# A mixture of eight experts in plain fp32 instead of fp32r halves

## The chip, the cores and the metric

One Trainium2 chip, one of its cores. The metric is the device time of the whole kernel in microseconds. TensorE (PE) does the matrix products, VectorE (DVE), ScalarE (ACT) and GpSimd (POOL) the rest, and DMA queues move data; SP is the sync engine that issues most of the DMAs.

## The reference

The kernel computes one graph layer on 1250 rows of 512 features: a graph convolution and a mixing layer, both added to the input, and on the result an attention layer with eight heads and a mixture of eight experts. The change touches only the mixture. In the reference:

```python
x = _layernorm(x + sa, g1, beta1)
t = x.reshape(-1, D)                       # 1250 x 512
idx = jnp.argmax(t @ Wg + bg, axis=-1)     # one expert of 8 for each row
h = jax.nn.gelu(jnp.einsum('td,edh->teh', t, W1) + b1, approximate=False)   # 512 -> 256
y = jnp.einsum('teh,ehd->ted', h, W2) + b2                                  # 256 -> 512
moe = jnp.einsum('ted,te->td', y, jax.nn.one_hot(idx, E))
return _layernorm(x + moe, g2, beta2)
```

The router's argmax needs products of nearly fp32 exactness ahead of it. The kernel computes only the chosen expert of each row.

## The kernel before

**Exact products out of fp32r.** Most products split each operand into a part that fp32r holds (a ScalarE or GpSimd copy, `_h`) and the rest (a subtraction, `_l`), and add up three products: h x h, h x l, l x h.

**Stages.** Graph convolution, mixing layer, projections q, k, v; then 80 units of attention (8 heads of 10 row tiles); then the tail that matters here:

- Output projection W_O (`project`, L985), 12 products of 512 columns for each of ten tiles, and the row of its bias (L987, 16 rows deep: 8 rows of high halves, 8 of low ones). The first six tiles are begun early (`project_early`). DVE adds the residual (L1734), takes the moments (L1335, L1336), turns variances into roots (L1362 to L1365, with a square root by ScalarE) and normalises (L1387, L1389) into `tok`.
- Router: PE transposes `tok` (L1035) and forms the logits in plain fp32 with 8 columns (L1022). DVE does some 30 small steps: argmax, ranks within experts, and 17 blocks of 128 places, each of one expert. `token_i` says which row stands at which place, and three words hold the expert of each block (3 bits each), read into registers (`value_load`, L1059).
- SP stores `tok` to DRAM; GpSimd gathers the rows of each block with indirect DMAs, `token_gather` (L669) and `residual_gather` (L677).
- 17 expert blocks. PE: `block_columns` (four transposes, L1068), `up` (a bias product with b1, 16 rows deep, L1077, and 12 fp32r products of 256 columns with the tokens stationary and the weights of the expert moving, L1081), `hidden_columns` (two transposes of the gelu's output, L1090), `down` (a bias product with b2, L1098, and 6 products of 512 columns, L1102). ScalarE: the high parts (L1279, L1291) and gelu (L1285); DVE: the low parts (L1827, L1832), `block_sum` (L1838, L1840, L1841), roots for groups of blocks, `block_final` (L1846, L1848). GpSimd scatters the finished block (L684) and gathers the next ones.

PE's order is: columns n+2, up n+1, hidden columns n, down n-1. DVE runs one or two `block_final` behind each sum, and has a list of waiting ones that is emptied at the end.

**The experts.** Eight loads of 1 MB. `expert_hi` (ScalarE, L1161, 128 x 2048) copies the high halves, and `expert_lo` subtracts: expert 4 and then 5, 7, 3 by GpSimd (L637), 0, 1, 2, 6 by DVE (L1756: one ahead of the logits' use, three behind `block_is`). They lie in the place of `act_h` and later tensors, so the last four are loaded only once the projection is done (`s_sa`). `block_bias` (L1272, ScalarE) spreads the one-hot of each block's expert over 128 columns, for the bias products.

Of the kernel before, what the change touches and what calls it, by code (L numbers as in the profile page):

```python
# [26 lines left out]
P = 128  # L27
# [19 lines left out]
EXPERT = 2 * KC * D  # L47
# [12 lines left out]
def gps_layer(nc, x, src, dst, w_all, w_experts, mix_bq, mix_bv, mix_rows, ffn_bq, ffn_bk,  # L60
              ffn_rows, wg, bg, b1, b2, out):
    ctx = ExitStack()
    with ctx:
# [31 lines left out]
        wo_h = place("wo_h", [P, KC, D], F32R, r_w + 22272)  # L95
# [40 lines left out]
        bias_raw = place("bias_raw", [2 * NE, HID + 2 * D], F32, r_w + 22272)  # L136
        res_stage = place("res_stage", [P, 2, D], F32, r_w + 27392)
        b2_hl = place("b2_hl", [2 * NE, D], F32R, r_rows)
        bo_hl = place("bo_hl", [2 * NE, D], F32R, r_rows + 2048)
        experts = place("experts", [P, NE * EXPERT], F32R, r_act)  # L140
        expert_raw = [place("expert_raw%d" % e, [P, EXPERT // 2], F32, r_act + e * EXPERT * 4 + EXPERT * 2) for e in range(NE)]
        tok = place("tok", [P, T, D], F32, r_p + 16384)
        tok_t = place("tok_t", [P, 2, D], F32, r_stage)
        xt_h = place("xt_h", [P, 2, D], F32R, r_stage)
        xt_l = place("xt_l", [P, 2, D], F32R, r_stage + 4096)
        hidt_h = place("hidt_h", [P, 2, HID], F32R, r_rows + 4096)
        hidt_l = place("hidt_l", [P, 2, HID], F32R, r_rows + 6144)
# [3 lines left out]
        b1_hl = place("b1_hl", [2 * NE, HID], F32R, at[0])  # L151
# [43 lines left out]
        hid = routed("hid", [P, 2, HID], F32)  # L195
        later = o
# [7 lines left out]
        o = later  # L204
        block_bias = routed("block_bias", [2 * NE, NB, P], F32R)
# [27 lines left out]
        block_is = routed("block_is", [2 * NE, NB], F32)  # L233
# [6 lines left out]
        half_no = small("half_no", [2 * NE, 3], F32)  # L240
# [109 lines left out]
        rank_bank, count_bank, token_bank = slot["N0"], slot["N1"], w_banks[3]  # L350
        xt_bank = [slot["W0"][:, 0:512], slot["W1"][:, 0:512]]
        up_bank = [slot["N0"], slot["N1"]]
        hidt_bank = [slot["W0"][:, 1024:1280], slot["W1"][:, 1024:1280]]
# [51 lines left out]
        s_eh, s_el, s_elp = sem("expert_hi"), sem("expert_lo_by_vector"), sem("expert_lo_by_gpsimd")  # L405
# [6 lines left out]
        s_xt, s_xth, s_xtl = sem("block_columns"), sem("block_columns_hi"), sem("block_columns_lo")  # L412
        s_up, s_gelu, s_ht = sem("up_done"), sem("gelu"), sem("hidden_columns")
        s_hth, s_htl = sem("hidden_columns_hi"), sem("hidden_columns_lo")
# [14 lines left out]
        EARLY, MIDDLE, LATE = [4], [5, 7, 3], [0, 1, 2, 6]  # L429
        BY_POOL = EARLY + MIDDLE  # L430

        def expert_part(e, part):
            o_ = e * EXPERT + part * EXPERT // 2
            return experts[:, o_:o_ + EXPERT // 2]

# [13 lines left out]
        def _(sp):  # L449
# [52 lines left out]
            for h in range(1, NH):  # L502
# [3 lines left out]
                if h == 2:  # L506
                    sp.wait_ge(s_rawclear, 1)
                    for half in range(2):
                        r = slice(half * NE, (half + 1) * NE)
                        sp.dma_start(bias_raw[r, 0:HID], b1).then_inc(s_braw, 16)  # L510
                        sp.dma_start(bias_raw[r, HID:HID + D], b2).then_inc(s_braw, 16)
                        sp.dma_start(bias_raw[half * NE:half * NE + 1, HID + D:], ffn_rows[1:2, :]).then_inc(s_braw, 16)
# [10 lines left out]
            def load_expert(e):  # L523
                sp.dma_start(expert_raw[e][:, :], w_experts[e]).then_inc(s_raw[e], 16)
# [9 lines left out]
            for e in MIDDLE:  # L534
                if e == 3:
                    sp.wait_ge(s_ctx, NH)
                load_expert(e)
            sp.wait_ge(s_sa, T)
# [10 lines left out]
        def _(pool):  # L549
# [25 lines left out]
            def biases_and_residuals():  # L575
# [3 lines left out]
                pool.wait_ge(s_braw, 96)  # L579
                o_ = 0  # L580
                for i, part in enumerate((b1_hl, b2_hl, bo_hl)):
                    w = HID if i == 0 else D
                    raw = bias_raw[:, o_:o_ + w]
                    o_ += w
# [77 lines left out]
            for n, e in enumerate(BY_POOL[1:]):  # L662
                expert_lo(e, 2 + n)
# [1259 lines left out]
```

## Time and profile before

| | us |
|---|---|
| median of 3 runs | 1137.19 (1136.93 to 1141.64) |
| profiled execution | 1133.89 |
| its span | 1132.1 |
| PE busy | 1012.8 (89%), 4922 products |
| PE weight loads | 735.0 (65%) |
| DVE busy | 776.8 (69%) |
| ACT busy | 367.4 (32%) |
| POOL busy | 207.8 (18%) |
| chain that ended last | PE 67%, DVE 21%, ACT 7%, issue 3%, DMA 1% |

The page cuts the span in 40 slices of 28.3 us. PE's busy tenths, and the granted clock in tenths, are near 9 nearly everywhere; the slice that begins at 991 us has PE at 4, and the clock is at 8, 5, 7 in the three slices from 962 to 1047. The tail from 950 us is some 16% of the span. Times in the rows below are in us from the span's start; a PE instruction's own duration contains some 0.15 us of pipeline, so that the distance from one start to the next is the better price.

### The profile page before, as it was taken

How to read it: one execution, taken by the hardware profiler on the slowest of the kernel's cores; microseconds unless marked ns; L12 is line 12 of the kernel's file. 1: busy time of each engine (PE TensorE's matmuls, PEld its weight loads, DVE VectorE, ACT ScalarE, POOL GpSimd, SP SyncE). 2: the span in 40 equal slices, each digit the busy share in tenths (PEclk: the TensorE clock that was granted, in tenths of full speed). 3: DMA queues.
4: the chain of work that ended last, by engine and by line, in shares of the span. 5: the costliest groups of instructions: out<-in, count | busy, mean ns of one | idle time of the engine just before them, and what ended most of it. 6: DMA issues, size and time to landing. Idle time of an engine off the chain costs nothing.

```text
span 1132.1 us, 13962 instructions
## 1 busy us (share of the span) xinstructions
PE 1012.8 (89%) x4922; PEld 735.0 (65%) x4922; DVE 776.8 (69%) x1401; ACT 367.4 (32%) x370; POOL 207.8 (18%) x157
## 2 busy tenths in 40 slices
PE   2969999999999998998999999999999899848992
PEld 1735655558888865886676766766676666646771
DVE  7467778783147576325788788888778755973897
ACT  2210111111112203211265556555465665322220
POOL 4420000001300060031073000000002014117452
PEclk9989999999899998999999999999999989857997
DMA  6200000000200022488113211202020022426240
GB/s 227 75 37 1 1 1 1 0 1 1 75 1 1 1 75 93 138 257 243 44 49 117 70 37 34 70 1 70 1 70 38 1 91 112 159 80 177 91 123 18
DMA packets 24316, 75.84 MB, mean 67 GB/s; under 512 B 5091, under 2 KB 5107, under 8 KB 21956
## 3 DMA queue, kind: packets, MB, share of 16 engines
q1 hardware_dynamic: 20180, 63.59, 17.9%
q0 software_dynamic: 4080, 11.48, 3.4%
q8 instruction: 38, 0.62, 0.2%
q14 instruction: 18, 0.15, 0.0%
HBM read 54.32 MB, written 22.62 MB: 68 GB/s over the span
## 4 chain that ended last, share of the span: by engine, by line
PE 67%; DVE 21%; ACT 7%; issue 3%; DMA 1%; DVEq 0%; SPq 0%; POOLq 0%; POOL 0%; ACTq 0%
PE W L797 10%; PE N L727 9%; PE W L738 8%; PE W L954 7%; PE W L856 6%; DVE piece_max L1637 5%; PE N L813 4%; DVE pr_l L1720 3%; PE W L934 3%; PE W L933 3%; ACT pr L1229 3%; ACT pr_h L1231 3%; PE N L902 2%; PE W L727 2%; PE N L1081 2%
## 5 line engine op out<-in xcount | busy, mean ns | idle before, releaser
L1637 DVE TENSOR_REDUCE piece_max<-N 128x1 f32<-128x512 f32 (+2 forms) x240 | 134.2, 588 | 39.1 <-PE N L903 38.1
L1720 DVE TENSOR_TENSOR pr_l<-pr,pr_h 128x1250 fp32r<-128x1250 f32 x80 | 120.1, 1501 | 37.7 <-ACT pr_h L1231 37.4
L1229 ACT ACTIVATE pr<-W 128x1250 f32<-128x1250 f32 x80 | 97.3, 1216 | 140.1 <-PE W L934 140.0
L1471 DVE TENSOR_SCALAR hot_src<-iota,edge_t 125x1280 bf16<-125x1280 f16 x177 | 101.0, 571 | 36.4 <-PE W L797 19.3
L797 PE MATMUL W<-hot_src,hot_dst 125*128 125x512 bf16 x531 | 112.2, 354 | 8.6 <-DVE hot_dst L1473 8.6
L1231 ACT ACTIVATE pr_h<-pr 128x1250 fp32r<-128x1250 f32 x80 | 99.9, 1249 | 2.5
L797 PEld LDWEIGHTS W<-hot_src,hot_dst 125*128 125x128 bf16 x531 | 40.6, 99 | 76.7 <-DVE hot_dst L1473 50.6
L613 POOL CAST w_h<-stage 128x2048 fp32r<-128x2048 f32 x8 | 15.3, 1918 | 332.1 <-PE N L727 227.8
L856 PE MATMUL W<-act_h,big 128*128 128x512 f32 (+3 forms) x240 | 64.5, 355 | 1.0 <-DVE big L1322 0.9
L902 PE MATMUL N<-big 128*128 128x512 f32 (+1 forms) x150 | 56.7, 378 | 9.0 <-DVE piece_max L1637 8.5
L954 PE MATMUL W<-pr_l,val_h 128*96 128x512 f32 (+2 forms) x240 | 61.2, 364 | 0.3
L954 PE MATMUL W<-pr_h,val_l 128*64 128x512 f32 (+2 forms) x240 | 61.3, 364 | 0.0
L954 PE MATMUL W<-pr_h,val_h 128*96 128x512 f32 (+2 forms) x240 | 60.5, 360 | 0.6 <-ACT pr_h L1231 0.6
L933 PE MATMUL W<-big 128*128 128x512 f32 (+1 forms) x150 | 54.8, 365 | 0.1
L903 PE MATMUL N<-big 128*128 128x512 f32 (+1 forms) x150 | 53.0, 356 | 0.0
L934 PE MATMUL W<-big 128*128 128x512 f32 (+1 forms) x150 | 52.4, 364 | 0.0
L1174 ACT ACTIVATE counts<-W 128x1282 f32<-128x1282 f32 x10 | 12.5, 1246 | 108.4 <-PE W L800 108.4
L954 PEld LDWEIGHTS W<-pr_h,val_h 128*96 128x96 f32 (+1 forms) x240 | 38.1, 163 | 14.7 <-ACT pr_h L1231 0.9
L856 PEld LDWEIGHTS W<-act_h,big 128*128 128x128 f32 (+1 forms) x240 | 42.1, 186 | 8.5 <-DVE big L1322 1.4
L954 PEld LDWEIGHTS W<-pr_l,val_h 128*96 128x96 f32 (+1 forms) x240 | 35.4, 164 | 15.3 <-DVE pr_l L1720 2.1
L1473 DVE TENSOR_SCALAR hot_dst<-iota,edge_t 125x128 bf16<-125x128 f16 x177 | 44.2, 250 | 0.0
L902 PEld LDWEIGHTS N<-big 128*128 128x128 f32 (+1 forms) x150 | 27.7, 185 | 23.1 <-DVE piece_max L1637 17.1
(370 smaller groups left out, 2281.2 us busy)
## 6 DMA issues: line engine op xcount, KB each, us to landing
stage<-in_w_all SPq DMA_DIRECT2D x10, 1024.0 KB, 4.8
qk_dram<-big SPq DMA_DIRECT2D x32, 320.0 KB, 4.4
expert_raw<-in_w_experts SPq DMA_DIRECT2D x8, 1024.0 KB, 6.1
big<-qk_dram SPq DMA_DIRECT2D x20, 320.0 KB, 7.9
stack_x<-qk_dram SPq DMA_DIRECT2D x12, 320.0 KB, 7.8
big<-qk_dram SPq DMA_DIRECT2D x5, 640.0 KB, 4.8
acc<-in_x SPq DMA_DIRECT2D x9, 256.0 KB, 4.3
x_dram<-acc SPq DMA_DIRECT2D x9, 256.0 KB
```

The lines of the kernel that those rows point to most:

```text
L727: last = pe.matmul(out_ap, a[:, k, sl], w[:, k, :], start=start and i == 0, stop=stop and i == len(steps) - 1)
L738: last = pe.matmul(out_t[:, c0:c1], w[:, k, m], a[:, k, c0:c1], start=i == 0, stop=i == len(steps) - 1)
L797: last = pe.matmul(o_[:, c0:c1], hot_dst[0:CE, b, :], hot_src[0:CE, b, c0:c1], start=False, stop=True, skip_group_check=True)
L856: last = pe.matmul(o_[0:rows(t), c0:c1], big[:, a + k, cols(t)], b[:, k, c0:c1], start=i == 0, stop=i == len(steps) - 1)
L902: pe.matmul(o_[0:rows(t), 0:c1 - c0], st[:, Q1, cols(t)], st[:, K1, c0:c1], start=True, stop=False)
L933: pe.matmul(o_[0:rows(t), c0:c1], st[:, K1, cols(t)], st[:, Q1, c0:c1], start=True, stop=False)
L954: last = pe.matmul(o_[0:DH if a is val_l else DH + ZR, c0:c1], a[0:r, t, h, :], b[0:r, i % 2, c0:c1], start=t == 0 and n == 0, stop=t == T ...
L1229: act.activation(pr[0:r, i % 2, 0:N], o_[0:r, 0:N], ACT.Exp).then_inc(drained["W0"], 1)
L1231: act.activation(pr_h[0:r, i % 2, 0:N], pr[0:r, i % 2, 0:N], ACT.Copy).then_inc(s_phi, 1)
L1471: dve.tensor_scalar(hot_src[0:CE, b, 0:NP], iota16[0:CE, :], edge_t[:, 0, bass.ds(c + b, 1)], None, ALU.is_equal)
L1637: dve.tensor_reduce(piece_max[0:r, t, c:c + 1], o_[0:r, 0:min(c1, N) - c0], AX.X, ALU.max) \
L1720: dve.tensor_tensor(pr_l[0:r, i % 2, 0:N], pr[0:r, i % 2, 0:N], pr_h[0:r, i % 2, 0:N].bitcast(F32), ALU.subtract).then_inc(s_plo, 1)
```

## The change

The experts stay as they are loaded, fp32, 2048 values per partition each, and nothing is split: `expert_hi` and `expert_lo` go, on all three engines, and so do `block_columns_hi/lo` and `hidden_columns_hi/lo`. The weights lie in the place of the attention's stacks and probabilities (`r_b`, 64 KB), so that all eight are loaded behind the last head, ahead of the end of the projection. `up` turns round: the weights are stationary and the tokens move, so that its output has the hidden values in partitions and `down` can use the gelu's output without a transpose. The stationary weights are read from a fixed address: ScalarE copies the 1024 columns of W1 of the block's expert into one of two places, `up_w`. The bias b1 is now a column for each block (two small products by PE ahead of the blocks, `up_bias`) that gelu adds. The row biases `b2_hl` and `bo_hl` are padded with zeros to 128 rows, and `block_bias` with them. PE's order becomes columns n+2, up n+1, down n.

```diff
-EXPERT = 2 * KC * D
+EXPERT = KC * HID + 2 * D
-        experts = place("experts", [P, NE * EXPERT], F32R, r_act)
+        experts = place("experts", [P, NE * EXPERT], F32, r_b)
+        up_w = place("up_w", [P, 2, KC * HID], F32, r_act)
+        hid_t = place("hid_t", [P, 2, 2, P], F32, r_act + 8192)
+        block_bias = place("block_bias", [P, NB, P], F32R, r_act + 10240)
...
-        EARLY, MIDDLE, LATE = [4], [5, 7, 3], [0, 1, 2, 6]
+        EARLY, MIDDLE, LATE = [3, 4], [5, 6], [0, 1, 2, 7]
+        def expert_of(eng):
+            words = [eng.value_load(word_i[0:1, i:i + 1], min_val=0, max_val=8 ** 7 - 1) for i in range(3)]
+            return [((words[n // 7] >> (3 * (n % 7))) & (NE - 1)) * EXPERT for n in range(NB)]
...
-            sp.wait_ge(s_sa, T)
+            sp.wait_ge(s_ctx, NH)
             for e in LATE:
                 load_expert(e)
...
+                pool.memset(b2_hl[:, :].bitcast(F32), 0.0).then_inc(s_bias, 1)
+                pool.memset(bo_hl[:, :].bitcast(F32), 0.0).then_inc(s_bias, 1)
...
-            def expert_lo(e, n):
-                pool.wait_ge(s_eh, n)
-                pool.tensor_tensor(expert_part(e, 1), expert_raw[e][:, :],
-                                   expert_part(e, 0).bitcast(F32), ALU.subtract).then_inc(s_elp, 1)
...
-                    last = pe.matmul(o_[0:rows(t), :], ones[0:2 * NE, 0:rows(t)].bitcast(F32R), bo_hl[:, :], start=False,
+                    last = pe.matmul(o_[0:rows(t), :], ones[:, 0:rows(t)].bitcast(F32R), bo_hl[:, :], start=False,
...
+            for j in range(2):
+                last = pe.matmul(bias_bank[:, j * NB:(j + 1) * NB], b1_f[:, j * P:(j + 1) * P], block_is[0:NE, :],
+                                 start=True, stop=True)
+            last.then_inc(s_upbias, 1)
...
             def up(n):
-                pe.wait_ge(s_xtl, n + 1)
+                pe.wait_ge(s_xtc, n + 1)
+                pe.wait_ge(s_upw, n + 1)
...
-                pe.matmul(o_, block_bias[:, n, :], b1_hl[:, :], start=True, stop=False)
-                for k in range(KC):
-                    for i, (a, part) in enumerate(((xt_h, 0), (xt_h, 1), (xt_l, 0))):
-                        w = where[n] + (part * EXPERT // 2 + k * HID)
-                        last = pe.matmul(o_, a[:, n % 2, k * P:(k + 1) * P], experts[:, bass.ds(w, HID)], start=False,
-                                         stop=k == KC - 1 and i == 2)
+                for j in range(2):
+                    for k in range(KC):
+                        last = pe.matmul(up_bank[n % 2][:, j * P:(j + 1) * P],
+                                         up_w[:, n % 2, k * HID + j * P:k * HID + (j + 1) * P],
+                                         xt[:, n % 2, k * P:(k + 1) * P], start=k == 0, stop=k == KC - 1)
...
             def down(n):
...
                 for j in range(2):
-                    for i, (a, part) in enumerate(((hidt_h, 0), (hidt_h, 1), (hidt_l, 0))):
-                        w = where[n] + (part * EXPERT // 2 + KC * HID + j * D)
-                        last = pe.matmul(o_, a[:, n % 2, j * P:(j + 1) * P], experts[:, bass.ds(w, D)], start=False,
-                                         stop=j == 1 and i == 2)
+                    last = pe.matmul(o_, hid_t[:, n % 2, j, :], experts[:, bass.ds(where[n] + (KC * HID + j * D), D)],
+                                     start=False, stop=j == 1)
...
+            where = expert_of(act)
+            def up_weights(n):
+                if n >= 2:
+                    act.wait_ge(s_up, n - 1)
+                act.activation(up_w[:, n % 2, :], experts[:, bass.ds(act.snap(where[n]), KC * HID)], ACT.Copy).then_inc(s_upw, 1)
...
+                for j in range(2):
+                    last = act.activation(hid_t[:, n % 2, j, :], up_bank[n % 2][:, j * P:(j + 1) * P], ACT.Gelu,
+                                          bias=up_bias[:, j, n:n + 1])
...
+            up_weights(0)
+            up_weights(1)
+            act.wait_ge(s_upbias, 1)
+            act.activation(up_bias[:, :, :].rearrange("p j n -> p (j n)"), bias_bank[:, 0:2 * NB], ACT.Copy).then_inc(s_upbias_c, 1)
             act.wait_ge(s_blockis, 1)
-            act.activation(block_bias[:, :, :], block_is[:, :].unsqueeze(2).to_broadcast([2 * NE, NB, P]), ACT.Copy) \
+            act.activation(block_bias[:, :, :], block_is[:, :].unsqueeze(2).to_broadcast([P, NB, P]), ACT.Copy) \
                .then_inc(s_sel, 1)
+            block_columns_out(0)
+            block_columns_out(1)
...
             for n in range(NB):
                 if n + 2 < NB:
-                    block_columns_hi(n + 2)
+                    block_columns_out(n + 2)
+                    up_weights(n + 2)
                 if n + 1 < NB:
                     gelu(n + 1)
-                hidden_columns_hi(n)
...
-            expert_lo(0)
...
-            for n in range(1, len(LATE)):
-                expert_lo(n)
...
             for n in range(NB):
-                if n + 2 < NB:
-                    block_columns_lo(n + 2)
-                hidden_columns_lo(n)
-                if n:
-                    block_sum(n - 1)
+                block_sum(n)
...
-                for _ in range(2 if len(waiting) > 4 else 1):
+                for _ in range(2 if n >= 11 else 1):
                     if waiting:
                         block_final(waiting.pop(0))
-            for n in waiting:
-                block_final(n)
-            block_sum(NB - 1)
-            scaled_roots(*GROUPS[-1])
-            block_final(NB - 1)
```

## Rows read from the trace of the kernel before

**Rows 1.** Chain of waits, 944 to 1027 us (start us, us, what)

```profile
950.86 4.89 DVE act_l L1691
...
966.26 4.56 DVE rs L1365
```

**Rows 2.** Windows: us, busy us of PE, weight load, DVE, ACT, POOL, clock, DMA

```profile
944.00:955.00 11.00, 11.00 (x47) 8.16 (x45) 7.16 (x5) 7.60 (x9) 10.05 (x2) 1.00 0.27 101
...
990.00:1003.00 13.00, 12.61 (x65) 12.52 (x64) 7.75 (x15) 6.48 (x7) 0.00 (x0) 0.50 0.51 191
...
1024.00:1031.00 7.00, 6.61 (x26) 5.25 (x26) 1.38 (x2) 3.07 (x5) 5.17 (x7) 0.50 0.66 198
...
1034.00:1110.00 76.00, 70.98 (x394) 54.33 (x392) 62.29 (x143) 18.92 (x47) 36.66 (x35) 1.00 0.39 118
```

**Rows 3.** Timeline of DVE (start us, us, engine, line, operation)

```profile
927.62 1.45 DVE L1691 TENSOR_TENSOR act_l<-context_f,act_h 64x1250 fp32r<-64x1250 f32 x1
...
984.01 0.16 DVE L1365 SCALAR_TENSOR_TENSOR rs<-nr,rs 128x4 f32<-128x4 f32 x1
```

**Rows 4.** Timeline of POOL, 940 to 1003 us

```profile
944.37 10.05 POOL L637 TENSOR_TENSOR experts<-expert_raw,experts 128x2048 fp32r<-128x2048 f32 x2 [4.43 <-ACT experts L1161]
...
966.20 4.59 POOL L637 TENSOR_TENSOR experts<-expert_raw,experts 128x2048 fp32r<-128x2048 f32 x1 [11.78 <-ACT experts L1161]
```

**Rows 5.** Timeline of all engines, 1013 to 1026 us

```profile
1013.59 6.67 DVE L1756 TENSOR_TENSOR experts<-expert_raw,experts 128x2048 fp32r<-128x2048 f32 x3
...
1013.71 2.02 ACT L1272 ACTIVATE block_bias<-block_is 16x2176 fp32r<-16x2176 f32 x1 [11.65 <-DVE block_is L1821]
...
1014.06 7.38 POOL L669 DMA_INDIRECT tok<-tok_dram,token_i  x1 [43.27 <-DVE target_i L1816]
...
1021.74 1.03 POOL L669 DMA_INDIRECT tok<-tok_dram,token_i  x1 [0.30 <-issue]
...
1023.87 1.11 PE L1068 MATMUL W<-ident,tok 128*128 128x128 f32 x4 [11.89 <-DMA tok<-tok_dram,token_i]
```

**Rows 6.** Source view of L1059, TensorE's register loads (ns min/median/max, first and last start)

```profile
L1059 PEldq TENSOR_LOAD <-word_i x3: 299/301/306, 1013.6 to 1014.9; - x3
```

**Rows 7.** Timeline of PE over one expert block

```profile
1043.40 0.38 PE L1077 MATMUL N<-b_hl,block_bias 16*128 16x256 f32 x1
...
1043.71 0.51 PE L1081 MATMUL N<-experts,xt_h 128*128 x2
...
1045.25 0.38 PE L1090 MATMUL W<-ident,hid 128*128 128x128 f32 x2
...
1045.56 0.49 PE L1098 MATMUL W<-b_hl,block_bias 16*128 16x512 f32 x1
...
1045.98 0.73 PE L1102 MATMUL W<-experts,hidt_h 128*128 x2
...
1047.49 0.60 PE L1068 MATMUL W<-ident,tok 128*128 128x128 f32 x4
...
1048.02 0.38 PE L1077 MATMUL N<-b_hl,block_bias 16*128 16x256 f32 x1
```

**Rows 8.** Timeline of PE around fp32 products, 47 to 50 and 977 to 983 us

```profile
47.99 0.71 PE L778 MATMUL W<-diag,ones 80*10 80x320 f32 x2
...
48.63 0.50 PE L727 MATMUL N<-w_h,act_h 128*128 128x512 f32 x1
...
978.52 1.06 PE L1022 MATMUL W<-wg_f,tok_t 128*128 128x8 f32 x8 [0.25 <-ACT tok_t L1251]
```

**Rows 9.** Lines by form, 1043 to 1133 us (busy us, mean ns, idle before)

```profile
L1827 DVE TENSOR_TENSOR xt_l<-W,xt_h 128x512 fp32r<-128x512 f32 x12 | 8.2, 685 | 0.1
...
L1279 ACT ACTIVATE xt_h<-W 128x512 fp32r<-128x512 f32 x12 | 7.2, 597 | 24.2 <-PE W L1068 24.2
```

**Rows 10.** Timeline of all engines, 1110 to 1132 us

```profile
1112.74 0.39 PE L1102 MATMUL W<-experts,hidt_l 128*128 x1
...
1120.78 0.68 DVE L1838 TENSOR_TENSOR tok<-W,tok 128x512 f32<-128x512 f32 x1
```

More of the change, by code:

```diff
@@ L523, in load_expert @@
             def load_expert(e):
-                sp.dma_start(expert_raw[e][:, :], w_experts[e]).then_inc(s_raw[e], 16)
+                sp.dma_start(experts[:, e * EXPERT:(e + 1) * EXPERT], w_experts[e]).then_inc(s_raw[e], 16)
             sp.wait_ge(s_ctx, 6)
@@ L1058, in _ @@
             pe.wait_ge(s_expert, 1)
-            words = [pe.value_load(word_i[0:1, i:i + 1], min_val=0, max_val=8 ** 7 - 1) for i in range(3)]
-            where = [((words[n // 7] >> (3 * (n % 7))) & (NE - 1)) * EXPERT for n in range(NB)]
+            where = expert_of(pe)
+            pe.wait_ge(s_blockis, 1)
+            pe.wait_ge(s_braw, 80)
+            for j in range(2):
+                last = pe.matmul(bias_bank[:, j * NB:(j + 1) * NB], b1_f[:, j * P:(j + 1) * P], block_is[0:NE, :],
+                                 start=True, stop=True)
+            last.then_inc(s_upbias, 1)
             def block_columns(n):
@@ L1071, in up, with down @@
             def up(n):
[L1072 to L1073 removed]
+                pe.wait_ge(s_xtc, n + 1)
+                pe.wait_ge(s_upw, n + 1)
                 if n >= 2:
                     pe.wait_ge(s_gelu, n - 1)
[L1076 to L1082 removed]
+                for j in range(2):
[3 more added lines that the diff above has]
+                                         xt[:, n % 2, k * P:(k + 1) * P], start=k == 0, stop=k == KC - 1)
                 last.then_inc(s_up, 1)
[L1085 removed]
+            def down(n):
+                where[n] = pe.snap(where[n])
                 pe.wait_ge(s_gelu, n + 1)
[L1087 to L1094 removed]
                 if n >= 2:
@@ L1107, in _ @@
             block_columns(1)
+            for e in range(NE):
+                pe.wait_ge(s_raw[e], 16)
+            up(0)
             pe.wait_ge(s_sel, 1)
-            pe.wait_ge(s_elp, len(BY_POOL))
-            pe.wait_ge(s_el, len(LATE))
-            up(0)
             for n in range(NB):
@@ L1116, in _ @@
                     up(n + 1)
-                hidden_columns(n)
-                if n:
-                    down(n - 1)
-            down(NB - 1)
+                down(n)
         @block.scalar
@@ L1261, in _ @@
             sqrt_of_variance(*TOKEN_GROUPS[0])
-            expert_hi(MIDDLE[2])
             for t in range(T):
@@ L1268, in _, with block_columns_out @@
                     sqrt_of_variance(*TOKEN_GROUPS[2])
-                if t in (3, 4, 6, 9):
-                    expert_hi(LATE[(3, 4, 6, 9).index(t)])
-            act.wait_ge(s_blockis, 1)
-            act.activation(block_bias[:, :, :], block_is[:, :].unsqueeze(2).to_broadcast([2 * NE, NB, P]), ACT.Copy) \
-               .then_inc(s_sel, 1)
-            def block_columns_hi(n):
+            act.wait_ge(s_expert, 1)
+            where = expert_of(act)
+            act.wait_ge(s_sa, T)
+            for e in range(NE):
+                act.wait_ge(s_raw[e], 16)
+            def block_columns_out(n):
                 act.wait_ge(s_xt, n + 1)
@@ L1820, in _ @@
             dve.tensor_copy(word_i[:, :], word[:, :]).then_inc(s_expert, 1)
[L1821 to L1833 removed]
+            dve.tensor_scalar(block_is[:, :], expert_f[:, :], half_no[:, 2:3], None, ALU.is_equal).then_inc(s_blockis, 1)
             def block_sum(n):
```

127 lines of the change are left out of this document (35 added, 92 removed).

## The prediction

> **What bounds the kernel now.** I read the chain of waits first. Up to about 950 us the change touches nothing that stands on it, so the sum is made over the last 180 us. In that stretch the chain names two DVE instructions that are far too long for what they do: act_l L1691 with 4.89 us and rs L1365, four numbers per partition, with 4.56 us [rows 1]. The same lines take 1.45 us and 0.16 us elsewhere [rows 3]. Over both lies a GpSimd subtraction of expert weights, L637: two of them from 944.37 for 10.05 us, one from 966.20 for 4.59 us [rows 4]. L1365 ends at 970.81, L637 at 970.79. So a DVE instruction waits until the GpSimd one is over. The mirror image stands at the token gathers: DVE runs three expert subtractions (L1756) from 1013.59 to 1020.26; GpSimd's first gather starts at 1014.06 and takes 7.38 us, to 1021.44, where the next takes 1.03 us [rows 5]. TensorE has nothing to do until that gather lands, and starts at 1023.87 [rows 5].
>
> Then come 17 expert blocks. The windows view shows TensorE at its low level of 1.2 GHz (clock 0.50) in 1024 to 1031 and at 2.4 GHz (1.00) from 1034 to 1110, with PE busy 70.98 of 76 us and DVE 62.29 [rows 2]. One undisturbed block is 1043.40 to 1048.02, 4.62 us, and in it TensorE has no gap [rows 7]. At the end DVE is behind: the last down product starts its last instructions at 1112.74 and ends about 0.4 later, at 1113.1, but its sum starts only at 1120.78 [rows 10]. From that sum to the end of the span (1132.1) are 11.3 us: sum, root, final, store. So three things bound this tail in turn: stalls between DVE and GpSimd, TensorE's block, DVE's backlog.
>
> **The change part by part.** (1) *The hi/lo split of the experts goes.* Off GpSimd: four L637. That frees L1365: 4.56 less 0.16 is 4.4 us, and DVE alone is on the chain there, so I take all of it. L1691 gets 3.4 us shorter, but PE was busy 11.00 of the 11.00 us to 955 with its early projections [rows 2], so only what PE then waits counts; between 0 and 3.4 I take 0.4. What is late next is the router's logits: from 990 PE is busy 12.61 of 13 us at clock 0.50 [rows 2], bound by itself, and I let it shift as it is. If the shorter stalls kept its clock up it would be about 4 us better; the gaps ahead of it remain, so I count nothing. Off ScalarE eight copies of 2048 columns go, which were hidden behind PE. Sum so far: -4.8 us.
>
> (2) *The start of the expert stage* (times of the old trace, before that shift). Without L1756 the first gather takes 1.03 instead of 7.38 us: tokens at 1023.87 - 6.35 = 1017.5. But ScalarE is now late: after the expert words it loads three registers, two copies of 1024 weights, the bias columns, block_bias (2.02 us [rows 5], still 2176 columns on 128 instead of 16 partitions) and then the token columns. PE's three loads run from 1013.6, the last starts at 1014.9 [rows 6] and ends about 0.6 later, so 2 us; I take the same for ScalarE, done at 1015.6, plus 0.6 for ten waits and the address. The weight copy has no row; 512 columns take 0.597 us [rows 9] and the 2176 of block_bias 2.02 us, between them 1.05. So 1016.2 + 2 x 1.05 + 0.25 + 2.02 + 0.6 = 1021.2. up(0) starts at about 1021.3; before, it started behind the second set of token columns, at about 1026.5 (PE from 1023.87, the second gather 1.33 us behind the first, 1.11 us of transposes and a change of row count [rows 5]). Gain 5.2 us, of the 6.35 that the gather gives. The two b1 products (K = 8, 17 columns, between 0.2 and 2 us) are behind PE's own register loads at 1015.6 and ahead of ScalarE's need at 1018.3; cover 1.7 us.
>
> (3) *A block on TensorE.* What goes: the b1 product (1043.40 to 1043.71, 0.31 us, with a change of row count ahead of it), 12 products of 256 columns (to 1045.25, 1.54), two transposes (to 1045.56, 0.31), 6 products of 512 (1045.98 to 1047.49, 1.51); the b2 product costs 0.42 (1045.56 to 1045.98) with 16 rows, the four transposes 0.53 [rows 7]. What comes is plain fp32. Its price: the ranges product of 320 columns is two instructions, and the next begins 0.64 us later [rows 8]: 0.27 each, that is 640 column times at 2.4 GHz each, plus about 0.1 for the change of tile size; so four column times per column, in two instructions. Down: two products of 512 are 4 x 0.43 = 1.72 us. Up: eight of 128 are 16 instructions of 0.107 us streaming each; whether the weight load hides is the question. Eight fp32 instructions of 8 columns, nothing but load, take 1.06 us, at most 0.13 each [rows 8]; twelve fp32r of 256 columns, the same 0.107 us of streaming and as many weights, take 0.128 each, load included [rows 7]. So load and stream overlap: 16 x 0.12 = 1.92, bounds 16 x 0.107 = 1.7 and 16 x 0.24 = 3.8. The b2 product with 128 rows no longer changes the row count: between the 0.25 of a down product (1.51/6) and 0.42, taken 0.25; four transposes 0.45. Sum 1.92 + 1.72 + 0.25 + 0.45 = 4.34, with 0.05 for changes of kind 4.4 us, against 4.62. The trace agrees with one rule that speaks against this step, and the sum contains it already. The Trainium skill, page "FP8 and Floating Point Precision", section TensorE Precision Notes, says that true FP32 takes four passes through the array; three reduced ones were taken before, so by that rule the products alone get a third dearer, and only the vanished bias and transposes pay for it.
>
> (4) *ScalarE and DVE in a block.* ScalarE: 0.6 + 1.05 + two gelus of 128 columns (0.2 to 0.4 each) = 2.3 us, under 4.4. Its order (token columns n+2, weights n+2, gelu n+1) delays no one: the weights wait for up(n), which is done a whole down product earlier; gelu n is done long before down(n), which comes 2.4 us of PE work after up(n). DVE loses xt_l (0.685 us [rows 9]) and the half-size hidt_l, about 1.05 us of 62.29/76 x 4.62 = 3.8 us per block: 2.75 us, under 4.4. In the last six blocks two finals come per block, plus roots: DVE then gets up to 5 us late, less than the two blocks that down(n) leaves it, and is about 0.5 us late for the last sum. The backlog of 1120.78 - 1113.1 = 7.7 us is gone.
>
> (5) *Others.* The expert loads move earlier on SP's queue, ahead of the token stores; their 8 MB are the same, and their readers are later than before. Two GpSimd memsets (0.2 to 1.2 us) lie in the attention stage, where only the output projection 350 us later needs them. bo's product with 128 rows saves up to 0.3 us per tile of PE, where DVE is the bound: 0.
>
> **The sum.** From up(0) at 1021.3: 17 x (1.92 + 1.72 + 0.25) + 15 x 0.45 + 17 x 0.05 = 73.7 us at full clock. The low level lasts from PE's start to 1031 or more [rows 2], over 7 us; here dense work at half clock is 5 to 9.5 us, costing 2.5 to 4.8, taken 4. PE's end 1099.0, sum(16) at 1099.6, end 1099.6 + 11.3 - 4.8 = 1106.1, against 1132.1: -26 us. The profiled execution took 1133.89 us (span and 1.8 around it), which gives 1107.9; the median of the three runs is 1137.19, 3.3 us above it, which gives 1111.2. I say 1110.
>
> **Rivals.** *A, the first gather stays slow* (20%): 7.38 us may be the price of a first gather and not of DVE. For it: the six later microseconds have no second example. Against it: it ends 1.18 us after DVE's last subtraction, a gather's own length. Then tokens come at 1023.9 and up(0) at 1025.6, +4.3: 1114. The Trainium skill, page "SBUF — State Buffer", section Who interferes with whom, has a VectorE instruction with two SBUF inputs block a GpSimd one that reads SBUF, but infers that a tensor_tensor leaves descriptor generation alone; by the second half this rival holds, by the first my forecast. *B, logits at the full clock* (7%): 1106. *C, a wait in the block loop* (10%), ScalarE's copy or the gelu coming late: for it, three engines hand over in each block; against it, 2.3 of 4.4 us. With 5 us a block, +10: 1120. *D, the other side* (5%): fp32 weight loads are not hidden, 0.11 us for each of the 20 product instructions of a block, 2.2 x 17 = 37 us: 1147, slower than before. It breaks even at 27/340 = 0.08 us per instruction. Against it: the 0.128 of rows 7. For it: no fp32 product of 128 columns is in the trace. *The forecast itself* 58%, 1102 to 1116.
>
> **How the numbers follow.** 1110 is the likeliest case. The range takes in B, A, C in part and the bounds of clock and start: 1100 to 1122. Faster by over 0.5% (about what a measurement of this kernel can tell from no change), below 1131.5: the forecast, A, B, C and mild forms of D, 93%; within 0.5% 3%; slower 4%.
>
> **What would show it.** No DVE instruction of 4 us near 966; the first gather at about 1 us; up(0) 10 us earlier than before; blocks of 4.4 us with 16 up instructions 0.12 us apart and 4 down instructions 0.43 apart; PE without waits for ScalarE; the last sum within 1 us of PE's end. It is wrong if the up instructions are 0.2 apart, if L669 still takes 7 us, or if a block's gap is before up on ScalarE's weights.

## The result and the profile after

The changed kernel takes 1107.04 us (median of 4 runs, 1105.66 to 1109.6), the kernel before beside it 1137.06 us (4 runs, 1135.01 to 1141.64): ratio 0.9733, 95% interval 0.9698 to 0.9768, faster by 30 us. Measured once more later, beside other executions of the kernel before, the same kernel gave 1108.26 us against 1132.66 (ratio 0.9778), faster by 24.4 us: the medians of the kernel before differ by some 4 us from one measurement to the next. The profiled execution took 1107.64 us with a span of 1105.9 (before: 1133.89 and 1132.1). The head of the page, and what its engines did:

```profile
span 1105.9 us, 13769 instructions
...
PE 999.7 (90%) x4909; PEld 727.7 (66%) x4909; DVE 744.1 (67%) x1363; ACT 367.7 (33%) x380; POOL 180.0 (16%) x151
```

TensorE is busy 13 us less, DVE 33, GpSimd 28; ScalarE as long as before (the weights' copies have taken the place of the high halves). The busy times don't say where the 26.2 us of span went. The two traces laid beside each other at the same events do (start, us from the span's start):

| event | before | after | shift | gained on the way | forecast |
|---|---|---|---|---|---|
| first sum of the output projection (DVE) | 957.22 | 953.86 | -3.4 | -3.4 | -0.4 |
| last logits (PE) | 1002.30 | 994.55 | -7.8 | -4.4 | -4.4 |
| word of experts (DVE) | 1013.38 | 1005.51 | -7.9 | -0.1 | 0 |
| up(0), its first product (PE) | 1026.49 | 1013.03 | -13.5 | -5.6 | -5.2 |
| last block's sum (DVE) | 1120.78 | 1094.56 | -26.2 | -12.8 | -16.0 |
| end of the span | 1132.1 | 1105.9 | -26.2 | 0 | 0 |

*The start of the expert stage.* The timeline of all engines after, where [rows 5] stand for before:

```profile
1006.19 1.27 POOL L652 DMA_INDIRECT tok<-tok_dram,token_i  x1 [68.90 <-DVE target_i L1785]
...
1008.30 2.00 ACT L1249 ACTIVATE up_w<-experts 128x1024 f32 x2 [15.80 <-issue]
...
1009.93 1.11 PE L1056 MATMUL W<-ident,tok 128*128 128x128 f32 x4 [1.19 <-DMA tok<-tok_dram,token_i]
...
1010.21 0.18 ACT L1263 ACTIVATE up_bias<-W 128x34 f32<-128x34 f32 x1
1010.29 2.00 ACT L1265 ACTIVATE block_bias<-block_is 128x2176 fp32r<-128x2176 f32 x1
...
1011.35 1.11 PE L1056 MATMUL W<-ident,tok 128*128 128x128 f32 x4 [0.31 <-DMA tok<-tok_dram,token_i]
...
1012.20 1.07 ACT L1244 ACTIVATE xt<-W 128x512 f32<-128x512 f32 x2
...
1013.03 1.84 PE L1066 MATMUL N<-xt,up_w 128*128 128x128 f32 x7 [0.57 <-ACT xt L1244]
```

The first gather takes 1.27 us and not 7.38. TensorE has both sets of token columns by 1012.5 and then waits for ScalarE, which copies weights, up_bias and block_bias first: the order of the forecast's list, each item within 0.2 us of its price.

*A block.* The chain of waits after, in place of the timeline in [rows 7]: start, us, engine and line; every piece begins where the one before it ends.

```profile
1043.16 1.79 PE N L1066 x16
1044.94 0.23 PE W L1077
1045.17 1.72 PE W L1079 x4
1046.89 0.44 PE W L1056 x4
1047.33 1.79 PE N L1066 x16
```

From 1043.16 to 1047.33 are 4.17 us, against 4.62. The 16 instructions of `up` are 1.79/16 = 0.112 us apart, the four of `down` 0.43. The windows (as [rows 2]) show TensorE without a gap, and the low level in the stretch ahead:

```profile
974.00:1018.00 44.00, 28.13 (x148) 26.83 (x149) 22.13 (x66) 10.36 (x15) 9.37 (x9) 0.50 0.27 85
1022.00:1066.00 44.00, 44.00 (x271) 33.48 (x270) 31.70 (x70) 23.37 (x43) 26.25 (x26) 1.00 0.50 140
```

*The end.* From 1067.78, the twelfth block's sum, on the chain is on DVE (its longer pieces; L1795 is the block's sum, L1803 and L1805 a final):

```profile
1066.03 1.73 PE W L1079 x4
1067.78 0.70 DVE tok L1795
...
1071.70 0.76 DVE tok L1803
1072.48 0.75 DVE acc L1805
...
1074.68 0.61 DVE tok L1795
...
1079.32 0.61 DVE tok L1795
...
1086.15 0.61 DVE tok L1795
...
1087.73 0.70 DVE tok L1795
...
1094.63 0.61 DVE tok L1795
```

Six sums from 1067.78 to 1094.63 are 26.9 us; TensorE would need 5 x 4.17 less the two blocks without token columns, 20.0. It even waits for DVE ahead of its last product:

```profile
1082.12 1.88 PE L1079 MATMUL W<-experts,hid_t 128*128 x4
1086.90 0.77 PE L1077 MATMUL W<-b_hl,block_bias 128*128 128x512 f32 x1 [2.90 <-DVE tok L1795]
```

and behind these 2.9 us of idleness the clock is at its low level: the four instructions of the last `down` take 3.25 us instead of 1.88. DVE's backlog was cut from 7.7 us before to some 4 us (the last product ends at 1090.7), and not to 0.5; and TensorE's own end is already late by the wait and the low level.

### The profile page after: what moved, and what is told of

Read it like the earlier page. It is cut to its first block, busy times and chain, and to the rows that moved or that the text cites. A ratio compares the mean times of both kernels' runs of the same rounds, so it can differ in the third digit from the quotient of the medians.

```text
span 1105.9 us, 13769 instructions
## 1 busy us (share of the span) xinstructions
PE 999.7 (90%) x4909; PEld 727.7 (66%) x4909; DVE 744.1 (67%) x1363; ACT 367.7 (33%) x380; POOL 180.0 (16%) x151
## 4 chain that ended last, share of the span: by engine, by line
PE 69%; DVE 20%; ACT 7%; issue 2%; DMA 0%; DVEq 0%; ACTq 0%; POOLq 0%; SPq 0%
PE W L780 10%; PE N L710 9%; PE W L721 8%; PE W L937 7%; PE W L839 6%; DVE piece_max L1612 5%; PE N L796 4%; DVE pr_l L1695 3%; PE W L917 3%; PE W L916 3%; PE N L885 3%; ACT pr L1199 3%; ACT pr_h L1201 3%; PE N L1066 2%; PE W L710 2%
## 5 line engine op out<-in xcount | busy, mean ns | idle before, releaser
L1695 DVE TENSOR_TENSOR pr_l<-pr,pr_h 128x1250 fp32r<-128x1250 f32 x80 | 122.8, 1534 | 37.2 <-ACT pr_h L1201 36.8
```

The lines of the kernel that those rows point to most:

```text
L1695: dve.tensor_tensor(pr_l[0:r, i % 2, 0:N], pr[0:r, i % 2, 0:N], pr_h[0:r, i % 2, 0:N].bitcast(F32), ALU.subtract).then_inc(s_plo, 1)
```

## The experiments

All ratios are to the kernel before, run beside them. The point where a kernel stands when the attention ends differs from run to run, so the parts below are compared by stretches of the traces: from the first projection sum to the word of experts, from there to up(0), from up(0) to the last sum, and from the word to the end of the span. From up(0) to the last sum the three traces of kernels with the split (before and the first two runs) take 94.3, 92.8 and 93.2 us, and the two of the kernel after 81.5 and 81.7, so a stretch of the old kind is known to about 1.5 us.

**Which half of the split cost what: GpSimd's.** In the kernel before, three of GpSimd's subtractions are replaced by memsets of the same tile, so that the low halves of experts 5, 7 and 3 are zero; nothing else changes.

```diff
-                expert_lo(e, 2 + n)
+                pool.wait_ge(s_eh, 2 + n)
+                pool.memset(expert_part(e, 1).bitcast(F32), 0.0).then_inc(s_elp, 1)
```

> The kernel before, in which GpSimd clears the low halves of experts 5, 7 and 3 with a memset instead of subtracting (so the low parts of three experts are left out of the products). Theory (a DVE instruction with two SBUF inputs waits while a GpSimd instruction reads SBUF): the memset reads nothing, so L1365 takes 0.16 us instead of 4.55 and L1691 1.45 instead of 4.88; the logits end 4.8 us earlier, and the kernel is 4.8 us faster than before (ratio 0.996). Rival 1 (any GpSimd instruction blocks DVE): L1365 still takes up to a memset's length, 1 to 2 us, and the gain is 3 us. Rival 2 (the long L1365 has another cause): 4.5 us as before, no gain.

Measured: 1127.55 us against 1134.39, ratio 0.9946 (0.9916 to 0.9977). Timeline of this kernel, where L1366 is L1365 of before:

```profile
966.78 1.81 POOL L664 MEMSET experts<- 128x2048 f32 x1 [18.20 <-ACT experts L1162]
966.86 0.16 DVE L1366 SCALAR_TENSOR_TENSOR rs<-nr,rs 128x4 f32<-128x4 f32 x1
...
980.69 0.60 ACT L1252 ACTIVATE tok_t<-W 128x512 f32<-128x512 f32 x1 [1.15 <-PE W L1036]
981.19 0.20 ACT L1131 ACTIVATE rs<-ve 128x4 f32<-128x4 f32 x1
981.51 0.18 DVE L1363 RECIPROCAL rs<-rs 128x4 f32<-128x4 f32 x1 [1.93 <-ACT rs L1131]
```

The 4.56 us of [rows 1] are gone with GpSimd writing the same 2048 columns under the same DVE instruction: so it is neither GpSimd's being busy nor its writing that shuts DVE out, and what the subtraction does beyond the memset is to read SBUF. But only 2.5 us arrive at the logits (first sum to last logits 45.1 before, 42.6 here). The rest became a new wait: DVE now reaches L1363 early and stands 1.9 us for ScalarE's square root, which is queued behind a copy of transposed tokens, and that waits for TensorE, whose transposes (L1036) come behind its last projection product. The forecast had "I take all of it". The ratio alone (2.6 to 9.5 us) holds both 2.5 and the 4.8 expected; it is the trace that tells them apart.

**DVE's half.** The same with DVE's three late subtractions.

```diff
-                expert_lo(n)
+                dve.wait_ge(s_eh, 1 + len(MIDDLE) + n + 1)
+                dve.memset(expert_part(LATE[n], 1).bitcast(F32), 0.0).then_inc(s_el, 1)
```

> The kernel before, in which DVE clears the low halves of experts 1, 2 and 6 with a memset instead of subtracting (left out of the products). Theory: nothing on DVE reads two SBUF operands while the first gather is issued; L669's first takes 1.0 to 1.3 us instead of 7.38, the first down product comes 6 us earlier, and the kernel is 6 us faster (ratio 0.995). Rival A of the prediction (a first gather costs 7 us by itself): still 7.4 us, no gain. Between: the memsets block it too, 2 to 4 us.

Measured: 1128.22 us, ratio 0.9946 (0.9916 to 0.9976).

```profile
1019.36 1.76 DVE L1824 MEMSET experts<- 128x2048 f32 x1 [0.37 <-issue]
1019.38 1.30 POOL L669 DMA_INDIRECT tok<-tok_dram,token_i  x1 [43.28 <-DVE target_i L1816]
```

The first gather takes 1.30 us beside a DVE memset. From the word to up(0) are 7.4 us instead of 13.1: these 5.7 us are all of what the change gained there (5.6). Rival A (a first gather is slow by itself) falls.

**Putting the stall back.** Three DVE subtractions of 2048 columns, both operands in SBUF, into scratch that nothing reads, are added to the kernel after, behind `block_is`; first with a wait for its own end behind each (`step`). Then come three reductions of about the same length with one input, with the same waits, and last three subtractions without a wait. The scratch tiles and their clearing are not shown.

```diff
+            for _ in range(3):
+                step(dve.tensor_tensor(scr_a[:, :], scr_a[:, :], scr_b[:, :], ALU.subtract))
```

> The changed kernel, with three idle DVE subtractions of 128 x 2048 with both operands in SBUF put back behind block_is (2.2 us each, as the removed ones), on scratch memory. Theory: the first gather takes 7 to 7.5 us again instead of 1.27 and up(0) starts about 5 us later (6.1 less the 1 to 2 us by which ScalarE was last): 1112 against 1107 of the changed kernel. Rival A: the gather stays at 1.3 us and the time at 1107.

```diff
+            for _ in range(3):
+                step(dve.tensor_reduce(root_w[:, 0:1], scr_b[:, :], AX.X, ALU.max))
```

> The same place and about the same DVE time (three reductions of 128 x 2048, one SBUF input each). Theory by the number of inputs: the first gather stays at 1.3 us and the kernel at 1107. Rival (a busy DVE of any kind delays a gather): 7 us and 1112, as in the run with two inputs.

```diff
+            for i in range(3):
+                dve.tensor_tensor(scr_a[:, i, :], scr_b[:, :], scr_b[:, :], ALU.subtract)
```

> The kernel after, with three DVE subtractions of 2048 columns, both operands in SBUF, between the router's last vector and the expert stage, this time without a wait between them (their results go to scratch that nothing reads). Theory (a two-input DVE instruction keeps a GpSimd gather out, and only a pause between two of them lets it in): the three take about 2.3 us each and lie at 1005 to 1012; the first gather, which begins at about 1006.2 and takes 1.27 us in the kernel after, takes 6 to 7.4 us and ends about 1.2 us after the last of them; up(0) starts at 1016 to 1018 instead of 1013.0, since the second gather and two sets of token columns still follow it. Rival (the gather of 2.96 us among the spaced subtractions was all that they cost it): again about 3 us, and up(0) within 1 us of 1013.5.

Timelines of the three, in this order:

```profile
1005.01 6.92 DVE L1796 TENSOR_TENSOR scr_a<-scr_a,scr_b 128x2048 f32<-128x2048 f32 x3
1005.48 2.96 POOL L654 DMA_INDIRECT tok<-tok_dram,token_i  x1 [69.28 <-DVE target_i L1789]
1008.74 1.77 POOL L654 DMA_INDIRECT tok<-tok_dram,token_i  x1 [0.31 <-issue]
1010.82 2.00 POOL L662 DMA_INDIRECT acc<-res_dram,token_i  x1 [0.30 <-issue]
```

```profile
1006.15 6.91 DVE L1796 TENSOR_REDUCE root_w<-scr_b 128x1 f32<-128x2048 f32 x3
1006.61 1.27 POOL L654 DMA_INDIRECT tok<-tok_dram,token_i  x1 [69.28 <-DVE target_i L1789]
```

```profile
1005.51 6.68 DVE L1795 TENSOR_TENSOR scr_a<-scr_b 128x2048 bf16<-128x2048 f32 x3
1005.97 7.37 POOL L654 DMA_INDIRECT tok<-tok_dram,token_i  x1 [69.00 <-DVE target_i L1788]
```

| kernel | DVE work over the gathers | first gather | word to up(0) | median, ratio |
|---|---|---|---|---|
| after | none | 1.27 | 7.5 | 1107.04, 0.9733 |
| spaced subtractions | 6.92, two inputs | 2.96 | 8.9 | 1107.49, 0.9767 (0.971 to 0.9824) |
| spaced reductions | 6.91, one input | 1.27 | 7.5 | 1107.89, 0.974 (0.9691 to 0.9788) |
| subtractions in a row | 6.68, two inputs | 7.37 | 12.9 | 1113.84, 0.9846 (0.9783 to 0.9908) |

The first run missed what was expected of it, about 7 us: the gather got in when DVE paused, however briefly, between two subtractions, and each of the next two gathers paid some 0.7 to 1 us. The run in a row restores the 7.38 us of [rows 5] to a hundredth. It differs from the first not by the waits alone: it reads one tile twice and writes bf16. The three subtractions of the kernel before read two tiles and write four bytes, have no wait for their own end between them either, and give the same 7.4 us, so the waits are what is left. In these traces the exclusion goes by the instruction: issued back to back, DVE does not let the gather in. The reductions, equally long, cost nothing. The 1.7 us in the first gather cost up(0) only 1.4: ScalarE was late anyway.

**The padding.** The kernel after with the row biases 16 rows deep again (rows 16 to 127 are zero, so the sums are the same).

```diff
-                pe.matmul(o_, block_bias[:, n, :], b2_hl[:, :], start=True, stop=False)
+                pe.matmul(o_, block_bias[0:2 * NE, n, :], b2_hl[0:2 * NE, :], start=True, stop=False)
```

and likewise in `project`.

> The changed kernel with the two row biases (b2 in the blocks, bo in the output projection) taken over 16 rows again. By the prediction the padding saves 0.3 to 0.4 us in each block and nothing in the projection: a block takes 4.5 instead of 4.17 us, DVE's lag at the end shrinks by 1.9 us, so +4.9 us in the blocks and 0 before them (1112). Theory after the run with GpSimd's memset, where the shorter stall uncovered a wait of 2.1 us of DVE for ScalarE's square root, which queues behind PE's projection: the padding is worth about 2 us there too (the logits end 7 us after word that the first sum started later than now), 1114 in all.

Measured: 1113.14 us, ratio 0.982 (0.9758 to 0.9882), from the word to the end 104.2 us instead of 100.4. Chain of waits, one block:

```profile
1036.12 1.79 PE N L1066 x16
1037.91 0.42 PE W L1077
1038.33 1.91 PE W L1079 x4
1040.24 0.44 PE W L1056 x4
```

The 16-row product lasts 0.19 us longer, and the one behind it 0.19 too: 0.39 us a block. Up(0) to the last sum is 85.3 us instead of 81.5, 3.8 us and not 17 x 0.39 = 6.6: from the twelfth sum on DVE sets the pace in both (26.7 us to the last sum here, 26.8 in the kernel after), so the padding counts in the first blocks only. And in the projection, where I valued it at nothing, it costs 1.9 us (first sum to last logits 42.6 against 40.7, the figure of the first experiment), by the same wait of DVE, here 976.20:

```profile
976.20 0.18 DVE L1337 RECIPROCAL rs<-rs 128x4 f32<-128x4 f32 x1 [1.92 <-ACT rs L1104]
```

With the padding the projection ends earlier, the square root runs at 973.38 and DVE finds it done at 975.65. The removal of the split gave 2.5 us, the padding opened the other 1.9.

**The weights' copy.** ScalarE copies each block's 1024 weight columns twice, the second time behind the first.

```diff
-                act.activation(up_w[:, n % 2, :], experts[:, bass.ds(act.snap(where[n]), KC * HID)], ACT.Copy).then_inc(s_upw, 1)
+                w_ = experts[:, bass.ds(act.snap(where[n]), KC * HID)]
+                act.activation(up_w[:, n % 2, :], w_, ACT.Copy).then_inc(s_upw2, 1)
+                act.wait_ge(s_upw2, n + 1)
+                act.activation(up_w[:, n % 2, :], w_, ACT.Copy).then_inc(s_upw, 1)
```

> The changed kernel with each copy of the up weights made twice by ScalarE (3.4 instead of 2.3 us of ScalarE per block of 4.17). Theory: the copy is hidden in the blocks, which stay at 4.17 us; only the two copies ahead of up(0) show, 2.1 us: 1109. Rival C of the prediction (ScalarE's copy or the gelu is what a block waits for): 1.05 us in each block, DVE's lag gone, 1119.

Measured: 1107.67 us, ratio 0.9756 (0.9698 to 0.9814). Windows, beside the row of after above:

```profile
1022.00:1066.00 44.00, 44.00 (x264) 32.63 (x262) 30.30 (x68) 33.46 (x55) 25.41 (x25) 1.00 0.45 138
```

ScalarE is busy 33.46 instead of 23.37 us and TensorE still 44.00 of 44. Up(0) comes 2.2 us later and the last sum is no further from it (80.6 against 81.5). In the block loop the copy is free, with at least the 1 us of the second one to spare; only at the start does it stand on the path. Rival C falls.

**DVE's backlog.** The kernel after with more, earlier root groups and two finals per block from the start.

```diff
-        GROUPS = [(0, 4), (4, 8), (8, 12), (12, 14), (14, 16), (16, 17)]
+        GROUPS = [(0, 4), (4, 7), (7, 10), (10, 13), (13, 17)]
...
-                for _ in range(2 if n >= 11 else 1):
+                for _ in range(len(waiting) if n == NB - 1 else 2):
```

> The changed kernel with the square roots of the block sums taken for blocks 0-3, 4-6, 7-9, 10-12, 13-16 (five groups, a root costs 2.2 us whatever its width) and two finals per block from the first group on. Theory: DVE is 6 us behind at the last sum only because eight finals and three roots fall into five blocks; with the work earlier and one root less the end comes 4.3 us earlier: 1103, and the last down product doesn't wait for DVE. Rival (the finals wait for the gathered residuals, so nothing can be done earlier): 1107.

Measured: 1105.12 us (6 runs), ratio 0.9736 (0.9692 to 0.978). By the ratios (0.9733 and 0.9778 for the kernel after) that is no clear difference. By the trace, DVE is with TensorE to the end (timeline):

```profile
1085.53 1.88 PE L1079 MATMUL W<-experts,hid_t 128*128 x4
...
1087.51 0.69 DVE L1795 TENSOR_TENSOR tok<-W,tok 128x512 f32<-128x512 f32 x1 [0.32 <-PE W L1079]
```

Up(0) to the last sum is 73.1 us instead of 81.5, so 8.4 us of the 81.5 were DVE's: its lag of 3.9 us behind the last product, TensorE's wait of 2.9 for it, and the rest mostly the last down at the low level. Four finals and their scatters now lie behind the last sum (16.5 us to the end instead of 11.3), which gives 5.1 back: 3.3 us remain (word to end 97.1 against 100.4), where 4.3 had been expected.

**The start.** TensorE does up(0) ahead of the second set of token columns, and ScalarE loads weights and both sets of token columns ahead of block_bias, and waits for the experts ahead of its register loads. The diff shows TensorE's part.

```diff
             block_columns(0)
-            block_columns(1)
             for e in range(NE):
                 pe.wait_ge(s_raw[e], 16)
             up(0)
+            block_columns(1)
...
```

> The changed kernel with ScalarE's order at the start of the blocks changed (up weights 0 and 1, bias columns, token columns 0 and 1, then block_bias; the waits for the experts ahead of the register loads) and PE's up(0) ahead of the second set of token columns. Theory: up(0) waits for ScalarE's token columns behind the 2.0 us of block_bias; it starts 1.5 us earlier, and since DVE's last 27 us shift along, the kernel takes 1105.5. Rival (up(0) is bound by the tokens' landing): under 0.5 us.

Measured: 1109.73 us (6 runs), ratio 0.9786 (0.9742 to 0.9831): not faster. Up(0) does come 1.1 us earlier behind the word (6.4), but the last sum is 85.4 us behind it instead of 81.5. Timeline of the gap:

```profile
1012.35 2.01 ACT L1267 ACTIVATE block_bias<-block_is 128x2176 fp32r<-128x2176 f32 x1
...
1014.41 0.90 PE L1056 MATMUL W<-ident,tok 128*128 128x128 f32 x4 [2.59 <-ACT block_bias L1267]
```

TensorE, in its own order, now needs block_bias and the second columns one after the other and stands 2.59 us, and its up(1) then passes at the low level (3.38 us, 2.27 in the kernel after). The first block's sum is 19.3 us behind the word instead of 16.4, and the last still 2.8 us later than there, so the whole loss lies at this start.

**Both, in milder form.** The root groups, and ScalarE's first token copy alone moved ahead of block_bias, TensorE's order as in after; beside it the kernel after once more, unchanged.

```diff
             act.activation(up_bias[:, :, :].rearrange("p j n -> p (j n)"), bias_bank[:, 0:2 * NB], ACT.Copy).then_inc(s_upbias_c, 1)
+            block_columns_out(0)
             act.wait_ge(s_blockis, 1)
...
-            block_columns_out(0)
             block_columns_out(1)
```

> The kernel after itself, unchanged, beside the next one: 1105 to 1109 us, ratio to before 0.970 to 0.978; the first token sum between 950 and 955 us, since it lay anywhere in there in kernels that are equal up to that point.

> The kernel after with the root groups (0,4), (4,7), (7,10), (10,13), (13,17), two finals per block from the start, and ScalarE's first copy of token columns ahead of block_bias (TensorE's order unchanged). Theory: from the word of experts to up(0) 6 us instead of 7.5, since up(0) no longer waits for block_bias; from up(0) to the last sum 73.1 to 75 us as with the root groups alone, as block_bias is only needed by down(0), 3 us later; median 1.5 to 3.5 us below the kernel after of the same call. Rival (as in the kernel where two up products were pulled ahead: TensorE gives the start back in a gap or in a longer low clock): up(0) to the last sum 75 to 77 us, and no more than 2 us below the kernel after.

Measured: the kernel after 1108.26 us (6 runs, 1104.06 to 1111.01), ratio 0.9778 (0.9732 to 0.9823); this one 1100.9 us (6 runs, 1097.92 to 1104.65), ratio 0.9713 (0.9666 to 0.9759). By medians it is 7.4 us below the kernel after, where 1.5 to 3.5 had been expected. From the word to the end it needs 94.95 us, the kernel after 100.39 and 100.56 in its two traces: 5.4 to 5.6 us gained, 3.3 of them with the root groups alone and 2.2 more with the start. Timeline of its start:

```profile
1009.21 0.60 ACT L1244 ACTIVATE xt<-W 128x512 f32<-128x512 f32 x1 [0.58 <-PE W L1056]
...
1009.71 2.01 ACT L1266 ACTIVATE block_bias<-block_is 128x2176 fp32r<-128x2176 f32 x1
...
1010.41 3.62 PE L1066 MATMUL N<-xt,up_w 128*128 128x128 f32 x16
...
1014.38 1.84 PE L1066 MATMUL N<-xt,up_w 128*128 128x128 f32 x15
```

Block_bias (2.01 us) lies under up(0) (3.62 us), TensorE has no gap, and up(1) streams at the high level at once. Up(0) is 6.66 us behind the word (6 expected, 7.5 in after), and the last sum 72.1 behind up(0).

## Why the prediction came out right, and which steps did not

The forecast time was 1110 us in a range of 1100 to 1122, and "faster" at 93%; measured were 1107.04. The predicted shift of the span, -26, was measured as -26.2, but that it agrees so well is luck: of the first 3.4 us 3.0 were not in it, and the last stretch gave 3.2 us less than was forecast. Two misses nearly cancel, and 2.4 us of the first one are a difference of clock between two executions (2 below).

1. *The split goes, -4.4 for L1365.* Measured -4.4 from first sum to last logits. The mechanism (GpSimd's subtraction holds DVE) was right: 0.16 us under a memset. The step "DVE alone is on the chain there, so I take all of it" was wrong: by itself it gives 2.5, since a 1.9 us wait for ScalarE's square root takes its place. And "where DVE is the bound: 0" for bo's padding was wrong: it gives the other 1.9. The logits stayed at the low clock, as taken (0.50 over 974 to 1018), so rival B did not come.
2. *Nothing before 950, and 0.4 for L1691.* The first sum came 3.4 us earlier. 2.4 of these are there when the last head's L1691 starts (950.86 before, 948.42 after), and they arise one head earlier, between the L1691 of the sixth head and that of the seventh, which are 44.97 us apart before and 41.97 after (0.6 us of these 3.0 are given back in the stretches around). Windows of the two:

```profile
882.65:927.62 44.97, 39.81 (x187) 28.61 (x185) 26.21 (x33) 29.63 (x24) 4.55 (x1) 0.92 0.17 58
883.00:924.97 41.97, 36.85 (x187) 26.79 (x185) 26.22 (x33) 27.81 (x23) 0.00 (x0) 1.00 0.18 62
```

The upper row is of the kernel before, with GpSimd's first subtraction (4.55 us) and a clock of 0.92; the lower is of the kernel after, with 1.00. The subtraction does not cost these 3.0 us: the first two runs have it and take 43.47 us at 0.96, and five of the ten traces without it take 43.5 us at 0.96 too. So this is the clock, which differs from one execution to the next in either kind of kernel; whether the split makes the low level more frequent, three traces against ten do not show. The other 0.9 us are the change's. From the start of that L1691 to the first sum are 6.36 us before, 5.63 under GpSimd's memset, 5.63 with 16 bias rows and 5.44 after: 0.7 for the split, where 0.4 was taken, and 0.2 for bo's padding. And "up to about 950 us the change touches nothing that stands on it" was wrong for some executions. In the run with DVE's memsets GpSimd's next subtraction happens to start at 943.14, ahead of DVE's L1656, which took 1.49 us in the kernel before (timeline):

```profile
943.95 5.10 DVE L1656 TENSOR_TENSOR big<-row_parts,tile_mask 64x1280 fp32r<-64x1280 f32 x1
```

and TensorE then stands 3.17 us for it.
3. *The start, -5.2.* Measured -5.6, and up(0) 7.5 us behind the word, where the forecast's 1021.3 puts it 7.9 behind. DVE's half alone gave 5.7. That ScalarE and no longer the gather would be last was right, item by item: weight copies 2.00 us for two (2 x 1.05), block_bias 2.00 (2.02 with 16 rows: the rows cost nothing).
4. *The block, 4.4 us.* Measured 4.17: up 1.79 (1.92 forecast), down 1.72 (1.72), b2 0.23 (0.25), columns 0.44 (0.45), changes of kind 0 (0.05). The weight loads are hidden wholly, so rival D (0.11 us per product) is not seen at all: 16 instructions are 0.112 us apart. The Trainium skill, page "FP8 and Floating Point Precision", section TensorE Precision Notes, has true fp32 take four passes. By the trace the products are indeed dearer than three fp32r ones, but by 15% and not by the third that the forecast worked out from that rule (3.51 us of up and down against 1.54 + 1.51 = 3.05 before [rows 7]), and what pays for it is bias, transposes and row count: 1.57 us before, 0.67 after.
5. *The low clock, 4 us.* Up(0), the columns and up(1) took 3.76, 0.85 and 2.27 against 1.79, 0.44 and 1.79: 2.9 us at the start. Another 1.4 us, in no term of the forecast, went to the last down (3.25 against 1.88) behind its wait for DVE.
6. *DVE "is about 0.5 us late for the last sum".* This is the step that failed. Without DVE's lag, up(0) to the last sum is 73.1 us (the root-group run); the kernel after took 81.5, the forecast said 78.3. Its prices stood in the trace of the kernel before: a sum is 1.6 us of DVE, two finals 3.0, the roots of a group 2.2. The last sums are 6.9, 4.6, 6.8, 1.6 and 6.9 us apart (26.9 in all), where TensorE's blocks would take 20.0. The forecast compared DVE's mean of 2.75 us with 4.4, and the lag with the two blocks of slack that keep TensorE from waiting; slack for TensorE is none for the end, since nothing lies behind it in which DVE could catch up. The mean was too low as well: it came from a window that closes at 1110, with finals still waiting. Measured are 31.80 us of DVE from 1013 to 1066 and 25.66 from there to 1094.6, that is 3.4 a block and 4.3 in the last six. TensorE's own part was 4.7 us under the forecast (3.6 in the blocks, 1.1 of the clock), and that hid most of the miss: 8.4 - 0.5 - 4.7 = 3.2.
7. *The end, +11.3.* Unchanged.

For the rival that the first gather stays slow, the Trainium skill's page "SBUF — State Buffer", section Who interferes with whom, has two statements that give different times here. That a VectorE instruction with two SBUF inputs contends with a GpSimd one that reads SBUF agrees with the runs above (4.56 us against 0.16 under a memset). That a tensor_tensor leaves descriptor generation alone, marked there as inferred, would have left the gather short, and the measurement decides against it: an indirect gather takes 7.37 us under three of them and 1.27 without. Which part of the gather waits, the reading of its row numbers or the writing of descriptors, no run here separates.

## What to carry to other kernels

Removing work that holds a shared resource gains more than its busy time, but only up to the next queue: walk to the second-latest release (here a square root behind a copy behind the projection) before the whole stall is booked as gain. Judge an engine that trails another by its load in the last blocks, item by item, and not by its mean: a backlog that no one waits for during the loop is paid in full at the end. And work that one engine does once (block_bias) belongs under the first long instruction of the other, in an order that leaves the second engine no gap; the version that starts earliest is not the one that ends first.

## What the runs showed of the hardware that was not expected

- DVE and GpSimd shut each other out by whole instructions: four numbers per partition took DVE 4.56 us under a GpSimd subtraction, and a gather under three two-input DVE subtractions takes 7.37 us when they are issued back to back and 2.96 when a wait lies between them.
- fp32 products of 128 moving columns stream at 0.112 us per instruction with every load of 128 x 128 fp32 weights hidden, though the loads alone are busy 33.48 of 44 us.
- A bias product of 16 rows among products of 128 makes a block 4.56 us, the same one padded with zeros to 128 rows 4.17: 0.19 us on itself and 0.19 on its successor.
- A start 1.1 us earlier that left a gap of 2.59 us ended 2.8 us later (word to end 103.2 against 100.4), with up(1) at the low level for 3.38 us; the version without a gap had up(1) at 1.84 us.
